# In each edge batch GpSimd issues the four gathers first and the two scatters after them

## The chip, the cores and the metric

The kernel runs on one core of a Trainium2 chip. The core has five engines that run side by side, each through its own list of instructions in order: TensorE (PE in the rows, with PEld for its weight loads), VectorE (DVE), ScalarE (ACT), GpSimd (POOL) and SyncE (SP, which here only issues transfers). They meet at semaphores. A transfer (DMA) is issued by an engine, runs on 16 DMA engines beside everything else, and raises a semaphore by 16 when it has landed. The metric is the device time of one execution in microseconds (us), the median of three runs; lower is better.

## The reference: what is computed

Two layers over 1250 nodes with 1024 features. Each layer adds a graph network and a linear attention to its input, then a mixture of experts. The change touches only the first layer's graph network, a GAT with 4 heads. Of it this matters:

```python
xl = (x @ Wl).reshape(n, H, D); xr = (x @ Wr).reshape(n, H, D)
msg = xl[src] + xr[dst]
act = jnp.where(msg > 0, msg, NEG_SLOPE * msg)
e = jnp.einsum('ehd,hd->eh', act, att)      # one score for each edge and head
m = jax.ops.segment_max(e, dst, num_segments=n)
```

There are 21250 edges (`src`, `dst`), and then a softmax over the edges of each target node and a weighted sum of `xl[src]`.

## The kernel before

The scores go into a dense table in device memory, `scores`, with one row of 4 heads for each pair of nodes (1250 x 1250 rows). It is first filled with -1e30 (by SP), then the self loops are written to its diagonal, and then each edge's score is written to its own row. A later stage, `gat_phase`, reads the whole table.

Edges are taken 128 at a time, one on each partition, in 168 columns; two columns make a batch (`EB = 2`), so there are 84 batches. For one column GpSimd issues two indirect gathers (`gather`, L525: 128 rows of 260 numbers from `xl` into the buffer `gl`, and 128 from `xr` into `gr`) and, much later, one indirect scatter (`scatter`, L532: 128 rows of 4 numbers from `e` into `scores`). Between them VectorE computes the batch in `EdgeTurns.step` (L587 to L591, four instructions), for which it first waits until the batch's four gathers have landed.

Three waits bind GpSimd. The first gather of batch b into a ring of 6 buffers waits until VectorE has finished batch b-6. The first scatter of a batch waits until VectorE has finished that batch. And every scatter waits until the scatter before it has landed, because all of them write one table and count one semaphore, `s_sc`:

```python
k = EB * b + j
pool.wait_ge(self.s_sc, 16 * (T + 1) + 16 * k)
pool.indirect_dma_start(self.scores, self.at(2, k), self.e[:, k, :], None).then_inc(self.s_sc, 16)
```

The order on GpSimd is written by hand in `Edges.gpsimd`, in steps b = 0 to 83. Step b issues the gathers of batch b+5 (`AHEAD`), up to step 78, and the scatters of the batches that `written` gives it: none in steps 0 to 7; one batch (b-8) in steps 8 to 24; two batches in steps 25 to 31, so that the distance shrinks; and one batch (b-1) from step 32 on. The last batch's follow at the end.

These steps are spread over three stages of the program, in which the other engines do other work. In `count_phase` (steps 0 to 23) PE, DVE and ACT build a table of edge counts. In `mix_phase` (steps 24 to 71) PE makes the products of the attention, DVE and ACT take their results out of PSUM, and DVE runs six edge batches for each of the eight slabs of 128 columns. In `output_phase` (steps 72 to 83) PE makes the output product. Each stage ends with its block's end and with `Phase.__exit__` (L66 to L68), where all engines meet: no engine starts the next stage before the last one has finished its list. Before the count stage GpSimd's step 8 is preceded by `diagonal` (L540, L541), which writes the self loops.

Of the kernel before, what the change touches and what calls it, by code (L numbers as in the profile page):

```python
# [468 lines left out]
class Edges:  # L469
# [77 lines left out]
    def gpsimd(self, pool, first, end):  # L547
        if first == 0:
            pool.wait_ge(self.s_cell, 1)
            for b in range(AHEAD):  # L550
                for j in range(EB):
                    self.gather(pool, b, j)
        for b in range(first, end):
            done = range(self.written(b - 1) if b else 0, self.written(b))
            if 0 in done:
                self.diagonal(pool)
            for j in range(EB):
                if b + AHEAD < BATCHES:
                    self.gather(pool, b + AHEAD, j)
                for d in done[:1]:  # L560
                    self.scatter(pool, d, j)
            for d in done[1:]:
                for j in range(EB):
                    self.scatter(pool, d, j)
        if end == BATCHES:
            for d in range(self.written(end - 1), end):
                for j in range(EB):
                    self.scatter(pool, d, j)
            pool.wait_ge(self.s_sc, 16 * (T + 1) + 16 * ET)
# [1545 lines left out]
def before_steps(ph, nc):  # L2115
# [25 lines left out]
    def tensor(pe, out, mask):  # L2141
# [4 lines left out]
        return ins  # L2146

    return ones, gpsimd, vector, ready, tensor


# [8 lines left out]
def pick_steps(ph, nc, prob, s_prob, most):  # L2159
# [47 lines left out]
    def vector(dve):  # L2207
# [29 lines left out]
        dve.wait_ge(s_picked, 1)  # L2237

    return picked, b_tensor, gpsimd, tensor, vector


# [1255 lines left out]
```

## Time and profile before

| | us |
|---|---|
| median of 3 runs | 3103.57 |
| the runs | 3101.79 to 3115.5 |
| the profiled execution, its time | 3099.88 |
| its span (first to last instruction) | 3098.2 |
| PE, DVE, ACT, POOL busy in the span | 2669.0, 1624.2, 948.1, 805.9 |
| last edge gather and last edge scatter start at | 875.6, 916.3 |

The profiled execution lies 3.7 us under the median, and 1.7 us of its time lie outside its span. In a row of the time line the first number is the start in us from the span's start, the second the duration; an instruction of GpSimd on a transfer lasts as long as its issuing, not until the transfer lands. What stands in square brackets is the idle time of the engine just ahead of the instruction and what ended it: "issue" is time with no wait, "DMA scores<-..." the landing of such a transfer, "POOLq L68" the meeting of all engines at the end of a stage. The page's own chain of waits covers only the end of the program and says nothing on the stages of the change.

### The profile page before, as it was taken

Reading aid. Unit: us, or ns where it says so; the run is one execution under the profiler, and the core shown is the slowest. Engines: PE = TensorE matmul, PEld = TensorE weight load, DVE = VectorE, ACT = ScalarE, POOL = GpSimd, SP = SyncE. Lnnn points to the kernel's source line nnn. Section 1 sums busy time; section 2 is a strip of 40 time slices with the busy share of each in tenths; the row PEclk is TensorE's granted clock in tenths of the full one; section 3 lists DMA queues with packets and bytes.
Section 4 is the critical chain, followed back from the end, with each engine's and each line's share of the span. In section 5 each row is a group of like instructions: output and inputs, shape, how many; then the busy total and the mean of one; then the engine's idle time right before and its main releaser. Section 6 shows DMA issues by size and latency. Waiting matters only on the chain. (4 is left out here: it accounts for less than half of the span.)

```text
span 3098.2 us, 51737 instructions
## 1 busy us (share of the span) xinstructions
PE 2669.0 (86%) x19258; PEld 2520.8 (81%) x19258; DVE 1624.2 (52%) x3227; ACT 948.1 (31%) x1933; POOL 805.9 (26%) x790
## 2 busy tenths in 40 slices
PE   3777699999694987699958999899999989998278
PEld 3655599999694886588858999899998989998277
DVE  7488477777634775655545222254546232227455
ACT  4376333333202552144411000243333020011043
POOL 0277657777530332122200000000000000001244
PEclk7889899999895997599979999999999999999589
DMA  9763333343649872277653111111104561124173
GB/s 217 183 189 92 117 88 103 108 120 89 178 111 209 206 188 88 68 192 207 169 138 91 44 43 31 50 58 30 58 29 127 158 159 60 60 75 134 28 267 123
DMA packets 221773, 362.95 MB, mean 117 GB/s; under 512 B 38358, under 2 KB 164950, under 8 KB 220299
## 3 DMA queue, kind: packets, MB, share of 16 engines
q1 hardware_dynamic: 185117, 278.93, 32.0%
q0 software_dynamic: 36432, 80.98, 10.3%
q8 instruction: 148, 2.42, 0.3%
q14 instruction: 76, 0.62, 0.1%
HBM read 272.99 MB, written 98.18 MB: 120 GB/s over the span
## 5 line engine op out<-in xcount | busy, mean ns | idle before, releaser
L317 PE MATMUL mix_bank<-mix_wkv_hi,layer_act_hi 128*125 128x256 f32 x1280 | 360.8, 282 | 0.0
L318 PE MATMUL mix_bank<-mix_wkv_lo,layer_act_hi 128*125 128x256 f32 x1280 | 359.4, 281 | 0.0
L319 PE MATMUL mix_bank<-mix_wkv_hi,layer_act_lo 128*125 128x256 f32 x1280 | 359.1, 281 | 0.0
L317 PEld LDWEIGHTS mix_bank<-mix_wkv_hi,layer_act_hi 128*125 128x125 f32 x1280 | 237.7, 186 | 1.1 <-DVE sums_num L1535 0.2
L318 PEld LDWEIGHTS mix_bank<-mix_wkv_lo,layer_act_hi 128*125 128x125 f32 x1280 | 238.1, 186 | 0.3
L319 PEld LDWEIGHTS mix_bank<-mix_wkv_hi,layer_act_lo 128*125 128x125 f32 x1280 | 237.9, 186 | 0.0
L525 POOL DMA_INDIRECT edge_gl<-xl,edge_idx x168 | 171.4, 1020 | 182.1 <-POOLq L68 121.5
L532 POOL DMA_INDIRECT scores<-edge_e,edge_idx x168 | 179.4, 1068 | 136.3 <-DMA scores<-edge_e,edge_idx 91.7
L2977 PE MATMUL sage_pagg<-sage_z_hi,sage_cnt 125*125 125x256 f32 x800 | 192.8, 281 | 0.0
L2977 PE MATMUL sage_pagg<-sage_z_lo,sage_cnt 125*125 125x256 f32 x800 | 192.6, 281 | 0.0
L317 PE MATMUL out_bank<-out_w_hi,layer_act_hi 128*125 128x256 f32 x640 | 185.5, 290 | 8.2 <-DVE layer_act_lo L1900 6.0
L317 PE MATMUL sage_pz<-sage_wn_hi,layer_act_hi 128*125 128x256 f32 x640 | 182.8, 286 | 8.3 <-DVE sage_wn_lo L2789 7.6
L317 PE MATMUL sage_pown<-sage_ws_hi,layer_act_hi 128*125 128x256 f32 x640 | 181.4, 283 | 6.1 <-DVE sage_ws_lo L2789 4.9
L525 POOL DMA_INDIRECT edge_gr<-xr,edge_idx x168 | 171.2, 1019 | 51.2 <-issue 50.3
L318 PE MATMUL out_bank<-out_w_lo,layer_act_hi 128*125 128x256 f32 x640 | 181.8, 284 | 0.0
L318 PE MATMUL sage_pz<-sage_wn_lo,layer_act_hi 128*125 128x256 f32 x640 | 181.6, 284 | 0.0
L319 PE MATMUL out_bank<-out_w_hi,layer_act_lo 128*125 128x256 f32 x640 | 181.6, 284 | 0.0
L319 PE MATMUL sage_pz<-sage_wn_hi,layer_act_lo 128*125 128x256 f32 x640 | 181.1, 283 | 0.0
L318 PE MATMUL sage_pown<-sage_ws_lo,layer_act_hi 128*125 128x256 f32 x640 | 180.3, 282 | 0.0
L319 PE MATMUL sage_pown<-sage_ws_hi,layer_act_lo 128*125 128x256 f32 x640 | 180.1, 281 | 0.0
L844 PE MATMUL count_pa<-count_hot_s,count_hot_d 125*125 125x416 bf16 (+1 forms) x624 | 130.1, 367 | 25.4 <-DVE count_hot_s L758 22.4
L317 PE MATMUL mix_bank<-layer_act_hi,mix_wq_hi 128*128 128x416 f32 (+1 forms) x384 | 137.7, 358 | 14.7 <-DVE mix_wq_lo L1495 14.7
(554 smaller groups left out, 7524.4 us busy)
## 6 DMA issues: line engine op xcount, KB each, us to landing
ffn_raw<-in_L_ffn_w_dram SPq DMA_DIRECT2D x16, 2048.0 KB, 12.7
scores<-targets_hole SPq DMA_DIRECT2D x40, 546.9 KB
gat_sc<-scores SPq DMA_DIRECT2D x10, 2187.5 KB
ffn_raw<-in_L_ffn_W_dram SPq DMA_DIRECT2D x16, 1024.0 KB, 7.0
mix_raw<-in_L_mix_w_qkv_dram SPq DMA_DIRECT2D x24, 512.0 KB
sage_cnt<-at SPq DMA_DIRECT2D x20, 546.9 KB
layer_slab<-in_L_gnn_W_neigh_dram SPq DMA_DIRECT2D x8, 1024.0 KB, 5.5
layer_slab<-in_L_gnn_W_self_dram SPq DMA_DIRECT2D x8, 1024.0 KB, 5.5
```

Source lines behind the costliest of these rows:

```text
L317: pe.matmul(out, lhs[0], rhs[0], start=first, stop=False)
L318: pe.matmul(out, lhs[0], rhs[1], start=False, stop=False)
L319: return pe.matmul(out, lhs[1], rhs[0], start=False, stop=last)
L525: pool.indirect_dma_start(buf[:, slot, j, :], None, x, self.at(row, EB * b + j)).then_inc(self.s_g[slot], 16)
L532: pool.indirect_dma_start(self.scores, self.at(2, k), self.e[:, k, :], None).then_inc(self.s_sc, 16)
L844: ins = pe.matmul(pa[:, c, 0:n], hot_d[:, j, :], hot_s[:, j, o:o + n], start=False, stop=False)
L2977: ins = pe.matmul(pagg[u % 2][:, 0:SLAB], cnt[:, t, k, :], z[s][:, k, :], start=(k, s) == (0, 0), stop=(k, s) == (T - 1, 1))
```

## The change

Inside a step, the scatters are no longer issued between the gathers of the two columns. All gathers of the step come first, then all its scatters.

```diff
             for j in range(EB):
                 if b + AHEAD < BATCHES:
                     self.gather(pool, b + AHEAD, j)
-                for d in done[:1]:
-                    self.scatter(pool, d, j)
-            for d in done[1:]:
+            for d in done:
                 for j in range(EB):
                     self.scatter(pool, d, j)
```

No instruction, wait or transfer is added or taken away; steps without gathers (79 and later) or without scatters (up to 7) stay as they are. Step 8 is the first that differs, step 78 the last, and there are 16 such steps in the count stage (8 to 23), 48 in the mix stage (24 to 71) and 7 in the output stage (72 to 78).

GpSimd's list in step 8, before: `edge_gl` and `edge_gr` are the gather buffers, `edge_sc` is the semaphore of landed scatters, `edge_e` that of finished batches.

```order
L525 DMA edge_gl<-xl,edge_idx 128x260 [waits edge_e]
L525 DMA edge_gr<-xr,edge_idx 128x260
L532 DMA scores<-edge_e,edge_idx 1562500x4 [waits edge_sc,edge_e]
L525 DMA edge_gl<-xl,edge_idx 128x260
L525 DMA edge_gr<-xr,edge_idx 128x260
L532 DMA scores<-edge_e,edge_idx 1562500x4 [waits edge_sc]
```

The same step in the changed kernel:

```order
L525 DMA edge_gl<-xl,edge_idx 128x260 [waits edge_e]
L525 DMA edge_gr<-xr,edge_idx 128x260
L525 DMA edge_gl<-xl,edge_idx 128x260
L525 DMA edge_gr<-xr,edge_idx 128x260
L532 DMA scores<-edge_e,edge_idx 1562500x4 [waits edge_sc,edge_e]
L532 DMA scores<-edge_e,edge_idx 1562500x4 [waits edge_sc]
```

The first scatter has moved behind the second column's two gathers; the second scatter, which waits for the first to land, now stands right behind it.

GpSimd's list in step 25, the second of the mix stage and one of the seven with two batches of scatters, before:

```order
L525 DMA edge_gl<-xl,edge_idx 128x260 [waits edge_e]
L525 DMA edge_gr<-xr,edge_idx 128x260
L532 DMA scores<-edge_e,edge_idx 1562500x4 [waits edge_sc,edge_e]
L525 DMA edge_gl<-xl,edge_idx 128x260
L525 DMA edge_gr<-xr,edge_idx 128x260
L532 DMA scores<-edge_e,edge_idx 1562500x4 [waits edge_sc]
L532 DMA scores<-edge_e,edge_idx 1562500x4 [waits edge_sc,edge_e]
L532 DMA scores<-edge_e,edge_idx 1562500x4 [waits edge_sc]
```

And in the changed kernel:

```order
L525 DMA edge_gl<-xl,edge_idx 128x260 [waits edge_e]
L525 DMA edge_gr<-xr,edge_idx 128x260
L525 DMA edge_gl<-xl,edge_idx 128x260
L525 DMA edge_gr<-xr,edge_idx 128x260
L532 DMA scores<-edge_e,edge_idx 1562500x4 [waits edge_sc,edge_e]
L532 DMA scores<-edge_e,edge_idx 1562500x4 [waits edge_sc]
L532 DMA scores<-edge_e,edge_idx 1562500x4 [waits edge_sc,edge_e]
L532 DMA scores<-edge_e,edge_idx 1562500x4 [waits edge_sc]
```

Before, two of the four scatters stood right behind another one; now three do.

## Rows read from the trace of the kernel before

**Rows 1.** Time line (start, duration), end of the count stage, SP and GpSimd.

```profile
329.43 6.10 SPq L38 DMA_DIRECT2D at<-count_a_tr  x4
...
343.38 1.00 POOL L532 DMA_INDIRECT scores<-edge_e,edge_idx  x1 [0.31 <-issue]
351.64 0.20 POOL L1455 MEMSET mix_one<- 125x128 f32 x1 [7.26 <-POOLq L68]
```

**Rows 2.** Time line, end of the mix stage, PE and GpSimd.

```profile
776.92 0.35 PE L319 MATMUL mix_bank<-mix_q_hi,mix_sums_lo 128*128 128x416 f32 x1
...
789.63 1.00 POOL L532 DMA_INDIRECT scores<-edge_e,edge_idx  x1 [0.30 <-issue]
795.55 0.52 POOL L1872 MEMSET out_nil<- 128x512 bf16 x1 [4.92 <-POOLq L68]
```

**Rows 3.** SP's waits, 120 to 940 us: total, times, longest (L733, L1408: blocks' ends).

```profile
SPq L1408 <- PEq L1408: 45.7, 1, 45.7
...
SPq L733 <- PEq L733: 11.8, 1, 11.8
```

**Rows 4.** Time line, end of the output stage, SP and GpSimd.

```profile
916.34 0.97 POOL L532 DMA_INDIRECT scores<-edge_e,edge_idx  x1 [1.41 <-DMA scores<-edge_e,edge_idx]
918.22 14.98 SPq L38 DMA_DIRECT2D part<-out_res  x4
938.11 0.17 POOL L1065 MEMSET gat_vals<- 125x80 f32 x1 [20.79 <-POOLq L68]
```

**Rows 5.** The page's costliest groups: count and busy us, mean ns, idle before.

```profile
L532 POOL DMA_INDIRECT scores<-edge_e,edge_idx x168 | 179.4, 1068 | 136.3 <-DMA scores<-edge_e,edge_idx 91.7
```

**Rows 6.** Time line of GpSimd in the count stage, about step 10.

```profile
222.93 1.00 POOL L532 DMA_INDIRECT scores<-edge_e,edge_idx  x1 [0.30 <-issue]
226.73 1.18 POOL L525 DMA_INDIRECT edge_gl<-xl,edge_idx  x1 [2.81 <-DVE edge_e L591]
```

**Rows 7.** GpSimd's waits for a landed scatter, 208 to 352 us and 468 to 795 us.

```profile
POOL scores L532 <- DMA scores<-edge_e,edge_idx: 2.4, 3, 1.0
...
POOL scores L532 <- DMA scores<-edge_e,edge_idx: 8.2, 7, 3.3
```

**Rows 8.** GpSimd's waits, 352 to 467 us: total, times, longest.

```profile
POOL scores L532 <- DMA scores<-edge_e,edge_idx: 30.6, 14, 4.1
...
POOL scores L532 <- DVE edge_e L591: 3.8, 2, 1.9
```

**Rows 9.** Time line of GpSimd in the mix stage, steps 24 to 31.

```profile
361.82 1.00 POOL L532 DMA_INDIRECT scores<-edge_e,edge_idx  x1 [3.40 <-DMA scores<-edge_e,edge_idx]
365.69 0.97 POOL L525 DMA_INDIRECT edge_gl<-xl,edge_idx  x1 [2.87 <-DVE edge_e L591]
...
389.36 1.51 POOL L532 DMA_INDIRECT scores<-edge_e,edge_idx  x1 [1.91 <-DMA scores<-edge_e,edge_idx]
392.27 1.11 POOL L532 DMA_INDIRECT scores<-edge_e,edge_idx  x1 [1.40 <-DMA scores<-edge_e,edge_idx]
...
414.60 1.00 POOL L532 DMA_INDIRECT scores<-edge_e,edge_idx  x1 [1.34 <-DMA scores<-edge_e,edge_idx]
...
461.27 0.99 POOL L532 DMA_INDIRECT scores<-edge_e,edge_idx  x1 [3.61 <-DMA scores<-edge_e,edge_idx]
466.33 0.97 POOL L532 DMA_INDIRECT scores<-edge_e,edge_idx  x1 [4.08 <-DMA scores<-edge_e,edge_idx]
```

**Rows 10.** Time line of GpSimd in the output stage, scatters of batch 81.

```profile
901.38 0.97 POOL L532 DMA_INDIRECT scores<-edge_e,edge_idx  x1 [1.87 <-DMA scores<-edge_e,edge_idx]
903.75 0.97 POOL L532 DMA_INDIRECT scores<-edge_e,edge_idx  x1 [1.41 <-DMA scores<-edge_e,edge_idx]
```

**Rows 11.** Busy us by stretch: PE, PEld, DVE, ACT, POOL, then clock, DMA share, GB/s.

```profile
468.00:790.00 322.00, 306.72 (x2261) 302.67 (x2259) 235.52 (x454) 112.60 (x289) 242.25 (x240) 0.98 0.37 104
```

**Rows 12.** DVE's waits for gathers, 120 to 920 us: total, times, longest.

```profile
DVE edge_gl L587 <- DMA edge_gr<-xr,edge_idx: 5.5, 3, 3.9
```

**Rows 13.** GpSimd's waits, 795 to 940 us.

```profile
POOL scores L532 <- DMA scores<-edge_e,edge_idx: 50.5, 21, 6.0
```

## The prediction

> **What bounds the kernel now.** The page's own chain covers only the program's end, so I looked for what ends each of the three stages in which the edges are handled. All engines meet at a stage's end, so whoever is last there sets the time. At the end of the count stage SP is through with issuing its stores at 335.5 us, and GpSimd starts its last scatter at 343.4; the meeting ends at 351.6 [rows 1]. At the end of the mix stage PE's last product is over at 777.3 us, while GpSimd still issues gathers and scatters and starts its last one at 789.6, 0.30 us after the one before; the meeting is over at 795.6 [rows 2]. SP, which has only to arrive, sits 11.8 us at the end of the count block and 45.7 us at the end of the mix block [rows 3]. So GpSimd's list alone ends both stages, by some 5 us over SP, which arrives 11.8 us before the end, and 13 us over PE, and what is added to it there is added to the kernel. The output stage is different: GpSimd's last scatter starts at 916.3 us, while SP issues its last store at 933.2 (918.22 + 14.98) [rows 4]. There GpSimd has some 14 us to spare.
>
> What does GpSimd's list consist of? A scatter is issued in 1.07 us on average [rows 5], and the next instruction follows 0.30 us later when it waits for nothing [rows 2, 6]. From 468 us on it hardly ever waits: in 327 us it lost 8.2 us in seven waits for scatters that landed late [rows 7]. Today a step's first scatter has the two gathers of the second column behind it, and while they are issued it lands unseen.
>
> **What a scatter right behind a scatter costs.** The trace has this already, in steps 25 to 31, where the second batch of scatters follows the first. From 352 to 467 us GpSimd waited 30.6 + 3.8 = 34.4 us in 16 waits ahead of scatters [rows 8]; the "DVE" among them are batches finished long before, so I take them as landings too. Two of the 16, of 3.40 and 1.34 us, have gathers ahead of them [rows 9]. That leaves 29.7 us for 14 scatters that stand right behind another one, 2.12 us each, in place of the usual 0.30.
>
> Two corrections. Half of the 14 are the first scatter of a batch, which also waits for `edge_e`. In the quiet end of the output stage such a one waits 1.87 and the second scatter of a batch 1.41 [rows 10], in the mix stage 1.91 and 1.40 [rows 9]; the new wait is of the second kind, so I take 0.46 off seven of the 14: 26.5 us, 1.89 each. And two of the 14 are long, 3.61 and 4.08 [rows 9], while later only 7 of 80 landings (two in each of 40 steps) were too late for two gathers to cover [rows 7]. Without these two, the other twelve come to (26.5 - 3.15 - 4.08) / 12 = 1.60, that is 1.30 over the usual gap; the two long ones to 3.3 over it. At one long one in ten, **a changed step costs 0.9 x 1.30 + 0.1 x 3.3 = 1.5 us**. The bounds are 1.41 - 0.30 = 1.1, the quietest row, and 2.12 - 0.30 = 1.8, all 14 without corrections. The DMA share is 0.37 in the long stretch [rows 11] where most changed steps lie, so I stay near the middle.
>
> **The change part by part.** Nothing is added or removed; 71 steps change, and each gets one such wait. What waits behind it on GpSimd is the next step's four gathers, and behind those VectorE, which needs them five batches later. The second column's gathers go out 1.4 us earlier and the first scatter 2.6 us later than today; nobody waits for either: only the stage after the three reads the scores.
>
> The count stage has 16 changed steps: 16 x 1.5 = 24.0 us. Given back are the waits that a list which runs late, or that has four gathers instead of two behind a scatter, no longer makes: the 2.81 us for VectorE ahead of step 10 [rows 6], less the usual 0.30 (two changed steps ahead of it make up for it), and 2.4 us in three waits for landings [rows 7], less 0.9. **Net 20.0 us.** PE, DVE and ACT need no gather sooner than GpSimd brings it, even so: their part of the stage stays as it is, and they arrive earlier than GpSimd by that much more.
>
> The mix stage has 48. In step 24 a scatter lands 3.40 us late, and then GpSimd stands 2.87 us for VectorE [rows 9]; there the new order costs nothing. If VectorE finished that batch 2.6 us sooner, it would cost 1.5 too. The other 47 x 1.5 = 70.5 us. Given back: 8.2 us less 7 x 0.30 [rows 7], and 1.34 less 0.30 [rows 9], 7.1 in all. **Net 63.4 us.** VectorE cannot hide any of it, but will feel it: its batches run at GpSimd's pace, so it starts to wait for gathers, for which it now waits 5.5 us in three waits [rows 12]. I estimate 30 to 50 us in some 30 waits, since the last gathers of the stage's batches come five steps, some 45 us, before GpSimd is through. VectorE also empties PSUM for PE, so PE halts with it. That adds nothing as long as PE keeps up with GpSimd: it is busy 307 of 322 us at a clock of 0.98 [rows 11], and the same stretch would become some 380 us; only under 0.98 x 307 / 380 = 0.79 would PE be the last.
>
> The output stage has 7: 7 x 1.5 = 10.5 us, beside 14 us that PE's products and SP's stores cover [rows 4]. I cost it at nothing. Its landings are longer, 50.5 us in 21 waits, 2.4 each [rows 13]; at 2.4 - 0.30 for a step it is 14.7, still about even, and at the 3.3 of a long one it sticks out by some 9. Waits there that have two gathers ahead of them get shorter with four, so 0 to 10.
>
> The sum is 20.0 + 63.4 = 83 us. Against the profiled execution that is 3099.9 + 83 = 3183; the median lies 3.7 higher, so **3187 us**. With 1.1 a step: 63 x 1.1 - 11.1 = 58, 3162. With 1.8 and 10 in the output stage: 63 x 1.8 - 11.1 + 10 = 112, 3216.
>
> **The rivals.** *Not slower: the landing is short when no gathers follow the scatter.* Today two gathers are issued while the scatter is under way and may hold its semaphore back. Were the idle time ahead of the second scatter under 0.30 + 11.1 / 63 = 0.48 us, the waits given back would pay for it; with no wait at all the kernel would take 3103.6 - 11 = 3092. Against it: with no gather near, the scatter still waits 1.41 us [rows 10], three times the point from which this decides. I give it 3 in 100.
>
> *GpSimd isn't what ends a stage.* If something that the rows do not show held the meeting at the end of the mix stage, only the count stage would pay: 3104 + 20 = 3124. If it held the count stage's, 3104 + 63 = 3167, which the range holds. For it: the meetings last 7.26 and 4.92 us [rows 1, 2], longer than an empty one need be. Against it: SP's long waits [rows 3]. 5 in 100 for the first.
>
> *The first scatter lands later, because four gathers stand ahead of it.* Two gathers ahead cost nothing: behind a gather pair the wait is 1.91, in the quiet end without gathers 1.87 [rows 9, 10]. Four were never tried. If each of the new waits were like the longest seen, 4.08 [rows 9], a step would cost 3.8, the two stages 63 x 3.8 - 11 = 228 and the output stage 12 more: 3344; from 2.3 a step on it leaves my range. I give it 7 in 100. The Trainium skill has a rule for this, in "DMA: Bandwidth & Descriptors", section "Queues, rings and completion order": the write that raises the semaphore lands only after all earlier writes of that DMA engine, whatever queue they came from. By that rule the scatter would have to see the gathers ahead of it through; the 0.04 us between the two rows does not bear it out for two gathers.
>
> **How the numbers follow.** The forecast has 80 in 100, the rivals 3, 5 and 7, and 5 are left for what I did not see. The range takes the bounds of the step's price with the output stage's, 3162 to 3216, and some 10 us on each side for the rivals that lie near: 3152 to 3226. A measurement of this kernel tells about 0.5%, 16 us, from no change. Only the first rival and a part of the last 5 lie within that or below: faster 0.02, same 0.03, slower 0.95.
>
> **What would show it.** In the profile of the changed kernel the second scatter of each step should have some 1.4 to 1.8 us of idle time ahead of it, put down to the landing of the first, and the first scatter none; GpSimd's waits for landings should go from 91.7 us [rows 5] to some 180 to 200. The count stage should last some 20 us longer and the mix stage some 63, the output stage the same. SP's waits at the blocks' ends should go from 11.8 and 45.7 to some 32 and 80 or more, and VectorE should wait for gathers throughout the mix stage. I am wrong if the new waits differ from 1.5 us by more than 0.5, or if the stages do not grow by as much as GpSimd's list does.

## The result, and the profile after

The changed kernel takes 3168.2 us in the median of ten runs (3158.8 to 3178.4) and the kernel before 3114.1 in ten (3097.5 to 3120.7). The ratio is 1.019, 95% interval 1.017 to 1.021: some 52 to 66 us slower. A second comparison (below) gives 1.020 (1.017 to 1.023). 3187 was predicted, with 3152 to 3226 as the range.

GpSimd's list in the changed kernel's mix stage, one step and its neighbours (time line: start, duration, and in brackets the idle time ahead):

```profile
698.87 1.44 POOL L532 DMA_INDIRECT scores<-edge_e,edge_idx  x1 [1.41 <-DMA scores<-edge_e,edge_idx]
700.62 0.99 POOL L525 DMA_INDIRECT edge_gl<-xl,edge_idx  x1 [0.30 <-DVE edge_e L589]
701.91 0.96 POOL L525 DMA_INDIRECT edge_gr<-xr,edge_idx  x1 [0.31 <-issue]
703.18 0.95 POOL L525 DMA_INDIRECT edge_gl<-xl,edge_idx  x1 [0.30 <-issue]
704.43 1.09 POOL L525 DMA_INDIRECT edge_gr<-xr,edge_idx  x1 [0.30 <-issue]
705.82 1.00 POOL L532 DMA_INDIRECT scores<-edge_e,edge_idx  x1 [0.30 <-issue]
708.23 1.00 POOL L532 DMA_INDIRECT scores<-edge_e,edge_idx  x1 [1.41 <-DMA scores<-edge_e,edge_idx]
```

Four gathers at some 1.3 us each, a scatter that waits for nothing, and a second one that waits 1.41 us for the first to land: the same number as the quiet row of [rows 10]. Over steps 32 to 71, 40 steps, these waits come to this (waits: total, times, longest):

```profile
POOL scores L532 <- DMA scores<-edge_e,edge_idx: 69.0, 40, 4.0
```

One wait in each of the 40 steps, 1.73 us each, where before 8.2 us in seven stood [rows 7]. On the page, the scatters' group answers [rows 5]; 91.7 us have become 201.4, where some 180 to 200 were forecast:

```profile
L532 POOL DMA_INDIRECT scores<-edge_e,edge_idx x168 | 176.8, 1052 | 226.0 <-DMA scores<-edge_e,edge_idx 201.4
```

The ends of the count stage, the mix stage and the output stage, against [rows 1, 2, 4]:

```profile
374.69 0.98 POOL L532 DMA_INDIRECT scores<-edge_e,edge_idx  x1 [1.42 <-DMA scores<-edge_e,edge_idx]
383.01 0.20 POOL L1453 MEMSET mix_one<- 125x128 f32 x1 [7.34 <-POOLq L68]
...
841.18 0.36 PE L319 MATMUL mix_bank<-mix_q_hi,mix_sums_lo 128*128 128x416 f32 x1
841.57 0.59 DVE L1509 COPY sums_y<-mix_bank 128x416 f32<-128x416 f32 x1 [0.66 <-PE mix_bank L319]
...
875.68 0.98 POOL L532 DMA_INDIRECT scores<-edge_e,edge_idx  x1 [1.40 <-DMA scores<-edge_e,edge_idx]
881.67 0.52 POOL L1870 MEMSET out_nil<- 128x512 bf16 x1 [5.00 <-POOLq L68]
...
1009.83 0.97 POOL L532 DMA_INDIRECT scores<-edge_e,edge_idx  x1 [2.72 <-DMA scores<-edge_e,edge_idx]
1025.38 0.17 POOL L1063 MEMSET gat_vals<- 125x80 f32 x1 [14.58 <-POOLq L68]
```

GpSimd still ends the first two stages, now by more: DVE's last work of the mix stage is over at 842.2, some 34 us before GpSimd's last scatter is issued, and PE's last product at 841.5. The meetings last as long as before (7.34 and 5.00 us against 7.26 and 4.92), so all of GpSimd's added time is added to the stages. In the output stage GpSimd is through 14.6 us before the next stage, where it had 20.8; its added work there is covered. SP's waits at the two blocks' ends answer [rows 3], and DVE's waits for gathers [rows 12]:

```profile
SPq L1406 <- PEq L1406: 73.2, 1, 73.2
SPq L731 <- PEq L731: 28.8, 1, 28.8
```

```profile
DVE edge_gl L585 <- DMA edge_gr<-xr,edge_idx: 58.1, 18, 6.2
```

And the mix stage's long stretch (busy us of PE, PEld, DVE, ACT, POOL, then clock, DMA share, GB/s), against [rows 11]:

```profile
504.00:876.00 372.00, 311.68 (x2227) 305.79 (x2225) 233.17 (x453) 111.41 (x285) 242.35 (x240) 0.92 0.32 90
```

GpSimd is busy for the same 242 us in a stretch that is 50 us longer. PE is busy for 312 of 372 us; in part of its gaps it waits for DVE (25.9 us in eight waits there, 2.5 in two in the stretch of before). Its granted clock's mean fell from 0.98 to 0.92. Since PE is done 34 us before GpSimd even so, that does not lengthen the stage.

The profiled execution's span grew by 82.4 us, nearly what was forecast, but a part of that is chance. Step 8, the first changed one, started at 220.2 us instead of 208.0, and no changed step lies ahead of it. The stages themselves must be compared.

### The profile page after: what moved, and what is told of

The parts are those of the page before. It is cut to its first block and busy times, and to the rows that moved or that the text cites. A ratio compares the mean times of both kernels' runs of the same rounds, so it can differ in the third digit from the quotient of the medians.

```text
span 3180.6 us, 51737 instructions
## 1 busy us (share of the span) xinstructions
PE 2681.1 (84%) x19258; PEld 2528.6 (79%) x19258; DVE 1624.6 (51%) x3227; ACT 948.9 (30%) x1933; POOL 803.9 (25%) x790
## 5 line engine op out<-in xcount | busy, mean ns | idle before, releaser
L532 POOL DMA_INDIRECT scores<-edge_e,edge_idx x168 | 176.8, 1052 | 226.0 <-DMA scores<-edge_e,edge_idx 201.4
```

## The experiments

Two are repeats without an edit; the others change the order of GpSimd's list and nothing else. The table sets the stages of all profiles side by side, in us: where step 8 starts, from there to the end of the last scatter of step 23, then from the first GpSimd instruction of the mix stage to that of the output stage, and from there to that of the next stage.

| kernel | step 8 at | steps 8 to 23 | mix stage | output stage | ratio of times |
|---|---|---|---|---|---|
| before | 208.0 | 136.4 | 443.9 | 142.6 | 1 |
| before, again | 224.1 | 141.1 | 446.9 | 143.0 | |
| after | 220.2 | 155.5 | 498.7 | 143.7 | 1.019 (1.017 to 1.021) |
| after, again | 218.2 | 157.1 | 500.5 | 142.1 | 1.020 (1.017 to 1.023) |
| new order in the count stage alone | 223.1 | 155.3 | 443.2 | 142.4 | 1.005 (1.003 to 1.007) |
| new order in the mix stage alone | 219.1 | 144.7 | 497.9 | 142.4 | 1.017 (1.015 to 1.019) |
| one gather between the scatters | 214.8 | 139.2 | 457.1 | 143.6 | 1.004 (1.002 to 1.006) |
| scatters in every second step | 213.7 | 164.5 | 547.9 | 142.5 | 1.043 (1.039 to 1.047) |
| before, two steps moved on | 216.8 | 139.3 | 434.5 | 152.1 | 0.997 (0.995 to 0.999) |
| the same, again | 207.4 | 139.2 | 433.8 | 151.0 | 0.996 (0.994 to 0.998) |
| before, one step moved on | 216.9 | 142.0 | 437.4 | 142.5 | 0.997 (0.995 to 1.000) |

**Before and after, profiled again.** No edit.

> The kernel before, profiled a second time, to see how far stages move from one execution to the next. If my reading of the two profiles holds, the changed steps' stages are steady: from the first gather of step 8 to the last scatter's end of step 23 some 136 us, steps 24 to 71 some 438 us, the output stage some 143 us, each within 4 us. The 12 us by which the changed kernel's profile starts step 8 later than before's (220.2 against 208.0 us) lie ahead of every changed step; if they are only the spread of executions, step 8 should start anywhere from 205 to 222 us here. Rival: the order of the scatters does something to what lies ahead of it; then step 8 starts at 208 us within 3.

> The changed kernel, a second profile and more times. Mine: steps 8 to 23 take some 155 us and steps 24 to 71 some 493 us again (19 and 55 us over before), the second scatters wait 1.4 us in the median, and the time is 1.015 to 1.025 of before. Rival (the profile of the changed kernel was a slow execution in these stages, since its stages sum to 75 us and the medians differ by 54): steps 24 to 71 take under 480 us here.

Step 8 starts at 224.1 us in the second profile of before: the spread of executions, and the rival falls. In this profile GpSimd waits 11.21 us for VectorE ahead of step 8; in the first it waited 0.30 us there. It then waits again ahead of step 10, as in [rows 6]:

```profile
224.06 1.23 POOL L525 DMA_INDIRECT edge_gl<-xl,edge_idx  x1 [11.21 <-DVE edge_e L591]
...
243.78 1.18 POOL L525 DMA_INDIRECT edge_gl<-xl,edge_idx  x1 [2.81 <-DVE edge_e L591]
```

The lengths of the stages repeat within 5 us for steps 8 to 23 (4 were expected) and 3 us for the other two. The two orders lie further apart than that, in steps 8 to 23 and in the mix stage. After again takes 1.020; steps 24 to 71 take 494.7 us from the first gather to the last scatter's end (438.3 and 441.2 before), so the first profile was no outlier, and that rival falls.

**The new order in one stage alone.** The loop of before with a switch. This is the kernel with the new order in the count stage; for the mix stage the first line is `apart = b < COUNT_BATCHES or b >= MIX_END` (some lines without a change are left out):

```diff
+            apart = b >= COUNT_BATCHES
...
-                for d in done[:1]:
+                for d in done[:1] if apart else ():
                     self.scatter(pool, d, j)
-            for d in done[1:]:
+            for d in done[1:] if apart else done:
```

> The new order in steps 8 to 23 (count stage) alone, the old order behind them. Mine: GpSimd ends the count stage, so its 16 waits of 1.4 to 1.8 us less what is given back all count: steps 8 to 23 take some 155 us in place of 136, everything behind stays, and the time rises by 19 us, ratio 1.006 (1.003 to 1.009). Rival (something else holds the meeting at the stage's end, or the mix stage takes the loss back because its early batches no longer wait): no change in time.

> The new order in steps 24 to 71 (mix stage) alone. Mine: steps 24 to 71 take some 490 us in place of 438, PE's last product comes well ahead of GpSimd's last scatter, VectorE waits for gathers some 60 us in all, and the time rises by 52 to 63 us, ratio 1.017 to 1.020. With the count-only run it adds up to the whole change. Rival (the two stages hide parts of each other's loss): less than 45 us, so that the two runs do not sum to the whole.

The stage with the new order has the length that it has in the changed kernel, and the other stages have those of before. The ends of the mix and output stages in the first and in the second of these kernels:

```profile
385.71 0.20 POOL L1456 MEMSET mix_one<- 125x128 f32 x1 [7.34 <-POOLq L68]
828.91 0.52 POOL L1873 MEMSET out_nil<- 128x512 bf16 x1 [4.92 <-POOLq L68]
```

```profile
370.98 0.20 POOL L1456 MEMSET mix_one<- 125x128 f32 x1 [7.25 <-POOLq L68]
868.92 0.53 POOL L1873 MEMSET out_nil<- 128x512 bf16 x1 [4.99 <-POOLq L68]
```

828.91 - 385.71 = 443.2 us against 868.92 - 370.98 = 497.9 us. In time the count stage alone costs 0.0048 x 3114 = 15 us and the mix stage alone 0.0172 x 3114 = 54; together 69, where the whole change costs 52 to 66 (or 53 to 71 by the second comparison). So each of the two stages pays its own share, the output stage pays next to nothing, and neither rival holds. That the sum lies a little above the whole is within the intervals.

**One gather between the two scatters.** The first scatter stands ahead of the step's last gather. `gather` has got a list of which of its two transfers to issue, 0 for `gl` and 1 for `gr` (the new lines of the loop only; a step's second batch follows them as before):

```diff
+            ahead = b + AHEAD if b + AHEAD < BATCHES else None
+            if ahead is not None:
+                self.gather(pool, ahead, 0)
+                self.gather(pool, ahead, 1, (0,))
+            for d in done[:1]:
+                self.scatter(pool, d, 0)
+            if ahead is not None:
+                self.gather(pool, ahead, 1, (1,))
+            for d in done[:1]:
+                self.scatter(pool, d, 1)
```

> In each step gl, gr, gl, then the first scatter, then the last gather (gr), then the second scatter: one gather between the two in place of none (changed kernel) or two (before). Mine: the quiet landing is 2.4 us from the first scatter's start; its issue, one gather's issue and two gaps make 2.55, so one gather hides it, the second scatters wait 0.30 us in the median, and only the longer landings (some one in four) stick out by about a us: 5 to 15 us in all, ratio 1.002 to 1.005. Rival (it is the late scatter or the bunched gathers as such that cost, not the uncovered landing): as the changed kernel, 1.019.

```profile
604.39 0.95 POOL L526 DMA_INDIRECT edge_gl<-xl,edge_idx  x1 [0.31 <-issue]
605.65 0.99 POOL L533 DMA_INDIRECT scores<-edge_e,edge_idx  x1 [0.30 <-issue]
606.94 0.97 POOL L526 DMA_INDIRECT edge_gr<-xr,edge_idx  x1 [0.30 <-issue]
608.43 0.99 POOL L533 DMA_INDIRECT scores<-edge_e,edge_idx  x1 [0.53 <-DMA scores<-edge_e,edge_idx]
```

The 71 scatters with one gather ahead wait 0.30 us in the median and 0.92 in the mean, and the kernel is at 1.004. The gathers are nearly as bunched as in the changed kernel (three and one in place of four), yet most of the loss is gone: it is the uncovered landing that costs. What remains is 7 to 17 us: landings that one gather does not cover, as the 0.53 here. With the second gather of the old order the second scatters of steps 32 to 71 wait 0.32 us in the mean in before's first profile, with one gather 0.80.

**Scatters in every second step.** The steps' batches are kept in a list, and every second step issues them (the new lines only):

```diff
+            self.held += list(done)
+            if b % 2 or b + AHEAD >= BATCHES:
+                for d in self.held:
+                    for j in range(EB):
+                        self.scatter(pool, d, j)
+                self.held = []
```

> Scatters only in every second step, then those of both steps in a row behind the gathers: four in a row (eight in steps 25 to 31), so three uncovered landings for two steps in place of two, one of them of the kind that also waits for a batch. Mine: per two steps 1.75 + 2.2 + 1.75 less three gaps of 0.30 is 4.8 us against 2.9 in the changed kernel; the two stages lose some 135 us against before, ratio 1.040 to 1.048. Rival (the loss comes once from falling out of step with VectorE, and further uncovered landings are hidden in its waits for gathers): 1.019 to 1.025.

```profile
712.10 1.36 POOL L526 DMA_INDIRECT edge_gr<-xr,edge_idx  x1 [0.30 <-issue]
713.76 1.00 POOL L533 DMA_INDIRECT scores<-edge_e,edge_idx  x1 [0.30 <-issue]
716.68 1.02 POOL L533 DMA_INDIRECT scores<-edge_e,edge_idx  x1 [1.92 <-DMA scores<-edge_e,edge_idx]
719.59 0.97 POOL L533 DMA_INDIRECT scores<-edge_e,edge_idx  x1 [1.89 <-DVE edge_e L593]
```

1.043, as the price of a wait has it and not as the rival: the stages lose 24 us (164.5 against 140.5, the mean of before's order in six profiles) and 103 (547.9 against 444.7) where the changed kernel loses 16 and 54. For two steps there are three uncovered landings in place of two, and the third is of the dearer kind ahead of a new batch, 1.88 us in the median of 36, where a second scatter waits 1.42; and what is given back is given back only once. This kernel also bears on the rival on gathers that stand ahead. In 35 of these steps the first scatter has eight gathers ahead of it, and the second scatter's wait is 1.42 us in the median, against 1.41 behind four in the changed kernel and 1.41 behind none [rows 10]. The usual landing is not lengthened.

**A step or two of the list moved to the next stage.** The order within a step is that of before; GpSimd's mix-stage list ends two steps sooner, or one (then with `MIX_END - 1` in both places):

```diff
-                    edges.gpsimd(pool, COUNT_BATCHES, MIX_END)
+                    edges.gpsimd(pool, COUNT_BATCHES, MIX_END - 2)
...
-                    edges.gpsimd(pool, MIX_END, BATCHES)
+                    edges.gpsimd(pool, MIX_END - 2, BATCHES)
```

> The order of before, but GpSimd's steps 70 and 71 are moved from the end of its mix-stage list to the start of its output-stage list; VectorE's batches stay. Mine: GpSimd ends the mix stage by 13 us over PE and has some 14 us to spare in the output stage, so the mix stage ends some 13 us sooner, now with PE's and VectorE's last work, and the output stage grows by 0 to 5 us: ratio 0.996 to 0.998. Rival (the scatters and gathers of the two steps cost the output stage as much as they cost the mix stage, since its landings are long): 1.000.

> The order of before, with only step 71 moved from GpSimd's mix-stage list to its output-stage list. Mine: the mix stage ends 7 to 8 us sooner (GpSimd is then still the last, by some 5 us over PE), and the output stage, which grew by 9.5 us in the profile with two steps moved because VectorE waited 38.5 us for gathers there in place of 5.5, grows by 0 to 4 us: ratio 0.997 to 0.999. Rival (the output stage takes back all of it): 1.000.

> The two-steps kernel, profiled a second time. Its profile's mix stage is 9.4 us shorter than before's and its output stage 9.5 longer, which is no gain, but its times say 8 us. If the gain is real in these stages, the two stages together take 577 to 583 us here against before's 586.5; rival (it is the spread of executions): 586 again.

With one step moved the mix stage takes 437.4 us in place of 443.2 to 446.9 and the output stage is as long as before; the time follows, 0.997. So GpSimd's list really is what ends the mix stage: shorten it by 7.7 us of issuing, and the stage ends 6 to 9.5 us sooner. With two steps moved the mix stage gains only 3 us more and the output stage loses 9, where 0 to 5 were expected: VectorE now waits longer for gathers. With one step moved it hardly does. First two steps, then one:

```profile
DVE edge_gl L587 <- DMA edge_gr<-xr,edge_idx: 38.5, 11, 8.3
```

```profile
DVE edge_gl L587 <- DMA edge_gr<-xr,edge_idx: 11.4, 4, 7.0
```

The two stages sum to 586.6 and 584.8 us with two steps moved, and 586.5 and 589.9 before: the expected 577 to 583 did not come. Yet the times of that kernel are 0.996 and 0.997. Where these 8 to 12 us lie the profiles do not show, and it stays open. With one step moved stages and times agree, as far as one profile tells, at some 8 us gained over before. All three runs are faster than both kernels of this case, by 0.3 to 0.4% of before's time.

Letting the second scatter go without waiting for the first, by a semaphore of its own, wasn't tried: the two would write one table with nothing to order them.

## Why the prediction was right, and what was off

**What bounds the kernel** was read rightly. GpSimd's list ends the count and the mix stage and not the output stage; the runs with one stage's order changed show it for each stage, and the run with one step moved shows it from the other side.

**The mechanism** was right: one uncovered landing in each changed step, and the gathers, DVE and PE behind it cannot hide it. **The price of a step**, 1.5 us, was nearly right too. In steps 32 to 71 the second scatters' idle time is 69.0 / 40 = 1.73 us, 1.43 over the usual gap; in steps 8 to 23 the mean is 1.80, 1.50 over it. Over the three profiles with the new order in a stage the means are 1.37 and 1.43. What the price was put together from was less right: 1.30 over the gap in nine cases of ten and 3.3 in the tenth. In steps 32 to 71 of the first profile 27 of the 40 waits are 1.39 to 1.42 us, 1.1 over the gap, and the other 13 come to 2.40 in the mean, 2.1 over it. That the two errors cancel is luck.

**The mix stage's sum** was too large: 63.4 us were forecast, and 499.0 (mean of three) - 444.7 (mean of three) = 54 came, and 54 in time. Steps 32 to 71 grew by 48 us (372.0 against 323.9, means of three each), where 40 x 1.5 - 6.1 = 54 were forecast; the price of 1.37 in place of 1.5 is 5 of the 6. Steps 25 to 31, with two batches, were to cost 7 x 1.5 - 1.0 = 9.5 us and cost 5.3 (107.0 against 101.7). The new wait is there in each (1.4 to 1.5 us over the gap), but the step's last scatter now waits 1.2 to 1.5 us over the gap where it waited 1.6 to 1.8. That is a term given back that the prediction didn't have. Step 24, put at nothing, cost 0.9 (14.3 against 13.4): in the first profile its second scatter waits 6.20 us in place of 3.40, and VectorE's 2.87 us behind it are gone.

**The count stage's sum** was set against the shortest execution. 20 us were forecast. The new order takes 155.3 to 157.1 us in three profiles, the old one 136.4 to 144.7 in six, with a mean of 140.5: that is 16 us, and 15 in time. Against the one profile of the prediction, the fastest of the six, the new order's mean is 19.6 us longer, as forecast. The other five take 4.9 us more than that one: 2.2 are waits for VectorE (2.81 us in the first profile, and 2.81, 2.04 and 1.04 us in the second), 0.9 are waits for landings, and 1.8 are longer issuing. The new order's list is late, but it too waits for VectorE now and then (2.07 us in one of its three profiles, 2.80 in another). One execution showed one such wait, and I took it for the amount.

**The output stage** was costed at nothing and cost 1 us or less (143.7 and 142.1 against 142.6 and 143.0). Its second scatters waited long, 3.80 us in the mean of seven where it had been 2.24, but the first ones waited less (0.98 where it had been 1.74). Of the 14 us of cover some 6 were used up.

**VectorE** was to wait 30 to 50 us in some 30 waits; it waited 58.1 in 18. These waits are fewer and longer than thought. SP's waits were to be some 32 and 80 or more; they are 28.8 and 73.2. The second grew by 27 us and not by the stage's 54, because SP itself comes later: its waits for the mix stage's results of VectorE (`sums_num`) grew from 175.6 to 201.7 us.

**The rivals.** *The landing is short when no gathers follow:* it is not, 1.41 us. *GpSimd isn't what ends a stage:* it is. *Four gathers ahead lengthen the landing:* the usual one they do not, nor do eight, with waits of 1.41, 1.41 and 1.42 us behind none, four and eight. (The price from which this rival leaves the range is 2.1 us a step, not the 2.3 of the prediction: 63 x 2.1 - 11 = 121, which gives 3225.) In the output stage all seven second scatters of the changed kernel wait longer, 1.65 to 5.57 us, but landings were long there before as well [rows 13], and no run tells what makes them so.

The rule of the Trainium skill that was weighed there, in "DMA: Bandwidth & Descriptors", section "Queues, rings and completion order", by which the write that raises a semaphore lands only after all earlier writes of that DMA engine, is not tested by these medians. In the mix stage of the changed kernel those gathers whose landing the profile shows land 2.8 us after their issue in the median, and the last gather is issued some 1.3 us ahead of a scatter that itself lands 2.4 us after its start. So a usual gather is through before the scatter would have landed anyway. Whether the longer waits are those behind a late gather is not shown.

So of the 83 us forecast some 70 came in the stages (16 + 54) and 52 to 66 in time. The sign, the mechanism and the range were right. The middle of the range was too high by 9 us in the mix stage and 4 in the count stage, for the reasons above. What separates the stages' 70 us from the time is not settled: the program behind the output stage takes anywhere from 2147 to 2161 us in the eleven profiles, and a difference of some 10 us between single profiles and medians says little.

## What to carry to other kernels

A wait on an engine's own earlier transfer costs its landing less what stands between the two in that engine's list: here 2.4 us from start to start, so one other transfer of 1.27 us between them hides the usual landing, and two also most of the long ones. Whether it matters is read at the stage's end: the engine that arrives last pays in full for each such wait, even if it is busy for only a quarter of the program. Read the same stage in two executions before you count on the waits that will go away, since those vary most.

## What the runs showed of the hardware that was not expected

The usual landing of a small scatter (128 rows of 16 bytes) is the same with none, four or eight gathers issued ahead: a second scatter waits 1.41 or 1.42 us in the median. The first scatter of a batch, right behind another scatter, waits 1.88; it differs in that it also waits for VectorE's semaphore, though its batch is done, and why that takes 0.47 us more is not shown. In steps 32 to 71 of the changed kernel 27 of 40 waits lie between 1.39 and 1.42 us, and some three in ten are longer, up to 4.0. In the output stage, where the DMA share is 0.75 in place of 0.32 (882 to 966 us against 504 to 876), all seven are longer. And the stages ahead of the edges move by more than the change's small terms: step 8 started anywhere from 207 to 224 us in eleven profiles of kernels that do the same up to there.
